# A low-rank feed-forward stage: the layer norm's scale and shift applied by ScalarE instead of VectorE, its statistics taken two sequences ahead

### What does this kernel compute?

```python
x2 = _layernorm(h, ln2_g, ln2_b)      # (h - mean) * rsqrt(var + 1e-5) * g + b
hmid = jax.nn.gelu(x2 @ fc1_U @ fc1_V + fc1_b, approximate=True)
mlp_out = hmid @ fc2_U @ fc2_V + fc2_b
...
```

### What does the change do?

The statistics (`bn_stats`, `bn_aggr`) of sequence s + 2 are taken at step 6 of sequence s instead of those of s + 1 at step 0. GpSimd computes two more small tiles, the negated mean and `shift` = -mean * rstd, for s + 2 after its two additions of s instead of before them. ScalarE then normalises with `Identity(x * rstd + shift)`, two tiles after the GELUs of step 0 and two after those of step 1; VectorE does this no longer. The two turns move from steps 3 and 4 to steps 1 and 2, and their evictions (ACT and DVE) from steps 5 and 6 to 3 and 4. `rank_in` stays at step 5; its result is taken at step 6, before the GELU of step 7, instead of at the end.

```diff
--- before.py
+++ after.py
@@ -901,9 +901,10 @@
     K = F // P
     RING, PS_RING = 4, 2
     FINISH_AT = 3
-    NORM_WITH = [0, 2]
-    TURN_AT = [3, 4]
-    RANK_AT = 5
+    APPLY_AT = [0, 1]
+    TURN_AT = [1, 2]
+    RANK_AT, RANK_TAKE_AT = 5, 6
+    STATS_AT = 6
     TAKE_AT = [min(k + LOOKAHEAD, K - 1) for k in TURN_AT]
     assert R == P
 
@@ -939,6 +940,7 @@
         var_eps = sb("var_eps", [P, TT])
         minus_half = sb("minus_half", [P, TT])
         rstd = sb("rstd", [P, TT])
+        neg_mean, shift = sb("neg_mean", [P, TT]), sb("shift", [P, TT])
         xn = sb("xn", [P, TT, D])
         xT_hi, xT_lo = sb("xT_hi", [P, FB, SEQ], F32R), sb("xT_lo", [P, FB, SEQ], F32R)
         m1, m1_hi, m1_lo = sb("m1", [P, SEQ]), sb("m1_hi", [P, SEQ], F32R), sb("m1_lo", [P, SEQ], F32R)
@@ -961,6 +963,8 @@
         moments_done = signal("moments_done", TT)
         eps_added = signal("eps_added", 1)
         rstd_done = signal("rstd_done", 1)
+        neg_mean_done = signal("neg_mean_done", 1)
+        shift_done = signal("shift_done", 1)
         xn_done = signal("xn_done", TT)
         x_added = signal("x_added", 1)
         biased = signal("biased", 1)
@@ -1033,22 +1037,29 @@
             pool.wait_ge(consts_in, 16 * CONSTS)
 
             def norm(s):
+                if s:
+                    wait(pool, xn_done, s - 1, TT)
                 wait_alone(pool, alone_pool, moments_done.sem, moments_done.at(s, TT))
                 pool.tensor_scalar(var_eps[:, :], moments[:, :, 1], LN_EPS, None, ALU.add).then_inc(eps_added.sem, 1)
+                pool.tensor_scalar(neg_mean[:, :], moments[:, :, 0], -1.0, None, ALU.mult).then_inc(neg_mean_done.sem, 1)
                 wait(pool, eps_added, s, 1)
                 pool.tensor_tensor(rstd[:, :], var_eps[:, :], minus_half[:, :], ALU.pow).then_inc(rstd_done.sem, 1)
+                wait(pool, neg_mean_done, s, 1)
+                wait(pool, rstd_done, s, 1)
+                pool.tensor_tensor(shift[:, :], neg_mean[:, :], rstd[:, :], ALU.mult).then_inc(shift_done.sem, 1)
 
             norm(0)
+            norm(1)
 
             def step(s, slot, last):
-                if not last:
-                    norm(s + 1)
                 res_loads.wait(pool, s, slot)
                 x_loads.wait(pool, s, slot)
                 pool.tensor_tensor(res[:, slot], res[:, slot], x[:, slot], ALU.add).then_inc(x_added.sem, 1)
                 wait(pool, x_added, s, 1)
                 pool.tensor_tensor(res[:, slot], res[:, slot], fc2_b_all[:, :].unsqueeze(1).broadcast_to([P, TT, D]),
                                    ALU.add).then_inc(biased.sem, 1)
+                if s + 2 < SEQS:
+                    norm(s + 2)
 
             over_sequences(pool, step)
 
@@ -1068,6 +1079,15 @@
                 act.activation(m1[:, :], ps_m1[:, :], ACT.Identity, bias=rank_bias[:, 0:1])
                 act.activation(m1_hi[:, :], ps_m1[:, :], ACT.Identity, bias=rank_bias[:, 0:1]).then_inc(m1_hi_done.sem, 1)
 
+            def normalise(s, tiles):
+                wait(act, shift_done, s, 1)
+                if s:
+                    wait(act, turned, s - 1, FB)
+                for t in tiles:
+                    act.activation(xn[:, t, :], x[:, s % 2, t, :], ACT.Identity, bias=shift[:, t:t + 1],
+                                   scale=rstd[:, t:t + 1]).then_inc(xn_done.sem, 1)
+
+            normalise(0, range(TT))
             for f in range(FB):
                 turn(0, f)
             act.wait_ge(w_ready, 5)
@@ -1082,10 +1102,13 @@
                     wait(act, hid_used, s, k + 1 - RING)
                     act.activation(hid_hi[:, k % RING, :], ps_hid[:, k % PS_RING, :], ACT.Gelu_apprx_tanh,
                                    bias=fc1_b[:, k:k + 1]).then_inc(hid_act.sem, 1)
+                    if k in APPLY_AT and not last:
+                        n = APPLY_AT.index(k)
+                        normalise(s + 1, range(2 * n, 2 * n + 2))
                     for f in range(FB):
                         if k == TAKE_AT[f] and not last:
                             turn(s + 1, f)
-                    if k == K - 1 and not last:
+                    if k == RANK_TAKE_AT and not last:
                         take_m1(s + 1)
                 wait(act, hid_used, s, K)
                 act.activation(m2_hi[:, :], ps_m2[:, :], ACT.Copy).then_inc(m2_hi_done.sem, 1)
@@ -1107,19 +1130,15 @@
                 dve.wait_ge(halves_hi, i + 1)
                 dve.tensor_tensor(flat(lo), flat(src), flat(hi), ALU.subtract).then_inc(w_ready, 1)
 
-            def norm_part(s, slot, n):
-                if n == 0:
-                    x_loads.wait(dve, s, slot)
-                    for t in range(TT):
-                        dve.bn_stats(stats[:, t, :], x[:, slot, t, :]).then_inc(stats_done.sem, 1)
-                    wait_alone(dve, alone, stats_done.sem, stats_done.at(s, TT))
-                    for t in range(TT):
-                        dve.bn_aggr(moments[:, t, :], stats[:, t, :]).then_inc(moments_done.sem, 1)
-                if n == 1:
-                    wait(dve, rstd_done, s, 1)
-                    for t in range(TT):
-                        dve.tensor_scalar(xn[:, t, :], x[:, slot, t, :], moments[:, t, 0:1], rstd[:, t:t + 1],
-                                          ALU.subtract, ALU.mult).then_inc(xn_done.sem, 1)
+            def norm_stats(s):
+                x_loads.wait(dve, s, s % 2)
+                for t in range(TT):
+                    dve.bn_stats(stats[:, t, :], x[:, s % 2, t, :]).then_inc(stats_done.sem, 1)
+                wait_alone(dve, alone, stats_done.sem, stats_done.at(s, TT))
+                if s:
+                    wait(dve, shift_done, s - 1, 1)
+                for t in range(TT):
+                    dve.bn_aggr(moments[:, t, :], stats[:, t, :]).then_inc(moments_done.sem, 1)
 
             def turn(s, f):
                 wait(dve, turn_hi, s, f + 1)
@@ -1129,11 +1148,11 @@
                 wait(dve, m1_hi_done, s, 1)
                 dve.tensor_tensor(m1_lo[:, :], m1[:, :], m1_hi[:, :], ALU.subtract).then_inc(m1_split.sem, 1)
 
-            for n in range(2):
-                norm_part(0, 0, n)
+            norm_stats(0)
             for f in range(FB):
                 turn(0, f)
             take_m1(0)
+            norm_stats(1)
 
             def finish(s, slot):
                 wait(dve, biased, s, 1)
@@ -1151,13 +1170,13 @@
                                       ALU.subtract).then_inc(hid_split.sem, 1)
                     if k == FINISH_AT and not first:
                         finish(s - 1, 1 - slot)
-                    if k in NORM_WITH and not last:
-                        norm_part(s + 1, 1 - slot, NORM_WITH.index(k))
+                    if k == STATS_AT and s + 2 < SEQS:
+                        norm_stats(s + 2)
                     for f in range(FB):
                         if k == TAKE_AT[f] and not last:
                             turn(s + 1, f)
-                if not last:
-                    take_m1(s + 1)
+                    if k == RANK_TAKE_AT and not last:
+                        take_m1(s + 1)
                 wait(dve, m2_hi_done, s, 1)
                 dve.tensor_tensor(m2_lo[:, :], ps_m2[:, :], m2_hi[:, :], ALU.subtract).then_inc(m2_split.sem, 1)
 
```

### Where does the old version spend its time?

How to read it: one execution, slowest core, us unless ns; L and a number is a source line. 1 busy time by engine, 2 the same in 40 slices (tenths; PEclk the granted TensorE clock), 3 DMA queues, 4 the chain that set the end, 5 groups by cost and what they waited for, 6 DMA issues and landing times. The chain is left out here.

```text
span 4267.9 us, 63846 instructions
## 1 busy us (share of the span) xinstructions
PE 3632.6 (85%) x23104; PEld 2840.7 (67%) x23167; DVE 2440.3 (57%) x5852; ACT 2162.5 (51%) x3750; POOL 2003.7 (47%) x1823
## 2 busy tenths in 40 slices
PE   6799999995777577758998889998989689999998
PEld 5355555553555466647777777777777578888887
DVE  2577777774666577753445544444554377345554
ACT  0355555564555466654444444544444244456654
POOL 4667677631232255523334433334433266626775
PEclk9799999997888799978999988999998899999999
DMA  4455555541212111120000000000000053434442
GB/s 77 100 118 121 119 121 121 118 98 49 74 60 69 50 45 45 35 68 1 11 21 11 11 11 11 11 16 16 11 11 6 35 188 128 57 103 141 148 157 84
DMA packets 191473, 285.26 MB, mean 67 GB/s; under 512 B 24929, under 2 KB 172456, under 8 KB 182456
## 3 DMA queue, kind: packets, MB, share of 16 engines
q1 hardware_dynamic: 173800, 211.84, 20.0%
q0 software_dynamic: 17360, 69.34, 5.3%
HBM read 189.32 MB, written 93.39 MB: 66 GB/s over the span
## 5 line engine op out<-in xcount | busy, mean ns | idle before, releaser
L717 DVE CUSTOM_DVE_ANT_0 att_masked<-att_ps_s,att_mask_wide 128x512 f32<-128x512 f32 (+3 forms) x1024 | 453.3, 484 | 135.0 <-PE att_ps_s L835 108.4
L595 ACT ACTIVATE att_weights<-att_ps_t 128x512 f32<-128x512 f32 x640 | 365.2, 597 | 203.8 <-PE att_ps_t L852 203.1
L2766 ACT ACTIVATE moe_hid<-moe_ps_hid,moe_b_col 128x512 f32<-128x512 f32 x264 | 181.5, 688 | 305.6 <-PE moe_ps_hid L85 292.9
L83 PE MATMUL moe_ps_out<-moe_w_hi,moe_hid_hi 128*128 128x256 f32 x1056 | 302.9, 287 | 30.4 <-DVE moe_hid_lo L2881 29.7
L2881 DVE TENSOR_TENSOR moe_hid_lo<-moe_hid,moe_hid_hi 128x512 fp32r<-128x512 f32 x264 | 205.6, 784 | 181.3 <-ACT moe_hid_hi L2769 180.8
L85 PE MATMUL moe_ps_out<-moe_w_hi,moe_hid_lo 128*128 128x256 f32 x1056 | 299.6, 284 | 0.0
L84 PE MATMUL moe_ps_out<-moe_w_lo,moe_hid_hi 128*128 128x256 f32 x1056 | 298.7, 283 | 0.0
L850 PE MATMUL att_ps_t<-att_q_rows,att_k_rows 98*128 98x512 bf16 (+3 forms) x1024 | 278.4, 311 | 1.2 <-ACT att_weights L595 1.2
L835 PE MATMUL att_ps_s<-att_k_rows,att_q_rows 96*128 96x512 bf16 (+3 forms) x1024 | 255.2, 311 | 16.8 <-DMA att_k_rows<-att_heads 13.9
L1407 POOL TENSOR_TENSOR ffn_sq_acc<-ffn_sq_acc,ffn_hid_sq 128x512 f32<-128x512 f32 x112 | 156.2, 1394 | 183.0 <-ACT ffn_hid_sq L1462 180.3
L2392 PE MATMUL ssm_ps_y<-ssm_u_dt,ssm_decay 128*128 128x64 f32 x1024 | 162.0, 309 | 92.3 <-DVE ssm_xn L2217 60.0
(11 more groups left out here) (394 smaller groups left out, 11519.4 us busy)
## 6 DMA issues: line engine op xcount, KB each, us to landing
att_heads<-att_head_split SPq DMA_DIRECT2D x64, 384.0 KB, 2.5
att_k_rows<-att_heads SPq DMA_DIRECT2D x192, 128.0 KB
att_q_rows<-att_heads SPq DMA_DIRECT2D x32, 384.0 KB, 4.6
h<-att_h SPq DMA_DIRECT2D x16, 512.0 KB, 6.1
att_q_rows<-att_heads SPq DMA_DIRECT2D x32, 256.0 KB, 5.5
attended<-att_xb SPq DMA_DIRECT2D x16, 512.0 KB, 3.0
mlp_x<-attended SPq DMA_DIRECT2D x16, 512.0 KB, 6.0
mlp_res<-h SPq DMA_DIRECT2D x16, 512.0 KB, 5.2
```

Source lines behind the costliest of these rows:

```text
L83: pe.matmul(out, w_hi, x_hi, start=first, stop=False, skip_group_check=shared_bank)
L595: act.activation(weights[:, n % PT_SLOTS, :], ps_t[:, n % BANKS_T, :], ACT.Exp).then_inc(exp_done, 1)
L717: done = dve.tensor_tensor_reduce(masked[:, n % 3, at:at + size], bank[:, at:at + size], mask_wide[:, SEQ - size:SEQ], 1.0, -3.0e38, ALU.a ...
L2766: act.activation(hid[:, h % RING, :], ps_hid[:, h % RING, :], ACT.Relu, bias=b1_col[:, n % 3, k:k + 1])
```

### How fast was the old version?

| What | Value |
|---|---|
| time, median of 3 runs | 4272.86 us |
| the profiled execution: time, span | 4269.69 us, 4267.9 us |
| busy over the span: PE, DVE, ACT, POOL | 85%, 57%, 51%, 47% |
| the stage's GELU instructions run from, to | 1032.4 us, 1402.3 us |
| GELU (L1080), mean of one, 128x512 | 688 ns |
| GELU rounded (L1083), mean of one, 128x512 | 682 ns |
| "lo" part (L1150) by VectorE, mean of one, 128x512 | 694 ns |
| normalising (L1121) by VectorE, mean of one, 128x256 | 1442 ns |
| residual and bias additions by GpSimd (L1048, L1050), mean of one | 2381 ns, 2362 ns |
| 48 us of the steady stage (1208 to 1256): PE, DVE, ACT, POOL busy | 36.40, 32.71, 26.14, 13.18 us |
| granted TensorE clock in those 48 us | 0.86 |

### What was expected?

Bound: TensorE's stall behind VectorE's normalising beside GpSimd's additions. A sequence falls from 24 to about 20 us, gaining near 57 us, or 24 at the lower clock; weighed equally, 40 us gives 4233 us, range 4206 to 4262.

### Faster or slower?

The kernel now needs 0.71% less time.

The changed kernel takes 4241.96 us (median of 4 runs, 4233.91 to 4243.99); the kernel before took 4273.25 us in the same comparison. The ratio is 0.9929, with a 95% interval of 0.9916 to 0.9941: 31 us, or 0.7%, faster. The prediction was 4233 us, within 4206 to 4262.

What follows compares the result with a forecast made beforehand.

Steps and rivals of the forecast that it cites:

- the stall leaves the path: Mid-sequence: TensorE's 4.63 us stall behind VectorE's normalising, plus about 2.3 us lost to the clock, goes; some 7 us.
- a new pause of about 2.6 us: Sequence boundary: evictions, GELUs and a subtraction precede the last down product, covered by 0.7 us of matmuls; 0.70 us before.
- its case for slower: Both new pauses lower the clock; additions or late x hold VectorE 1 to 2 us; about 4283 us; slower 0.07.
- the second turn waits about 2 us: After step 2, the second turn needs the first's eviction, done by VectorE after finish at step 3; about 2 us.
- The clock after the new pauses: Matmuls after a 2.6 us pause may run at the lower clock, about 2.2 us a sequence; weighed about equally with full clock.
- about 20 us: Length of one sequence at full clock after the change, from 24 us; 15 sequences gain near 57 us.
- ScalarE has room: ScalarE, busy 26.1 us in 48, can take four small normalising instructions per sequence.

### Why was the prediction right, and where it was off?

**The main cause.** The changed kernel gains 31 us (4241.96 against 4273.25 us, ratio 0.9929) because a collision went away. VectorE's four normalising instructions had run beside GpSimd's residual and bias additions of 2.4 us each, and took 5.53 us; TensorE stood still for 4.63 us behind them, fifteen times in the stage, and then ran 5 us at a granted clock of 0.50. These are the two additions of one sequence before the change:

```profile
1204.32 2.38 POOL L1048 TENSOR_TENSOR mlp_res<-mlp_res,mlp_x 128x1024 f32<-128x1024 f32 x1
...
1206.77 2.34 POOL L1050 TENSOR_TENSOR mlp_res<-mlp_res,mlp_fc_b_all 128x1024 f32<-128x1024 f32 x1
```

The normalising instructions that began at 1204.37 and 1206.8 us, just behind them, took 2.47 and 2.49 us; the two that followed took 0.40 us each. The cause is the collision and not VectorE's load: with the additions only put ahead of GpSimd's norm in the old kernel, and the normalising left on VectorE, the four took 1.38 us and the kernel 4204.37 us against 4266.59 (ratio 0.9856), twice the gain of the change. The reverse was seen too: with the load of x issued earlier in the changed kernel, an addition began 0.10 us ahead of a VectorE subtraction, which took 2.78 us instead of 0.69; the pause of 4.63 us and the fallen clock were back, and the time was 4270.3 us against 4265.39 (ratio 1.0013).

**That the stall leaves the path, some 7 us a sequence.** Right. The trace of the changed kernel has no such pause in mid-sequence, and the stage's clock, over stretches of 48 us, rose from 0.86 to between 0.93 and 1.00.

**That a new pause of about 2.6 us stands at the boundary, where 0.70 us stood.** Right in kind, and its floor right in size: it lies between 2.54 and 2.98 us in nine of fifteen boundaries, at 3.66 to 3.87 us in five, and at 4.65 us in the first, where a GpSimd addition began 0.09 us ahead of the last subtraction and that took 2.80 us. The reason given was only half. ScalarE does evict the first rank before the last GELU, and that sets 2.5 us. But VectorE's statistics at step 6 also wait for x, up to 2.77 us, in front of the same subtraction. The prediction named the arrival of x in its case for slower and left it out of the sum. With the first rank taken after the last GELU alone the kernel took 4222.99 us against 4266.59, some 14 us better than the change, and pauses of 1.85 to 3.27 us stayed; with that and the earlier load of x together it took 4198.82 us against 4265.39, some 38 us better, with the clock at 1.00.

**That the second turn waits about 2 us.** Right in cause (it waits for VectorE's eviction of the first turn, behind the additions to the output), a little large: 19.7 us in 14 waits, 1.4 us each.

**The clock after the new pauses, weighed half and half.** The prediction gave a return of the lower clock, at 2.2 us a sequence, the same weight as the full clock: 1.1 us in the mean. The measured loss is about that. After some boundary pauses matmuls ran at the lower level at once (0.79 us the first after one of 2.54 us), after another of 2.54 us the whole sequence stood at 1.00, and the stage's mean clock was 0.95 where it had been 0.86, a loss of at most 1.15 us a sequence. That it met the middle of an even weighting is luck; what decides between the two cases stays open.

**The step that failed in size.** The adding up. The prediction took 24 us a sequence, some 7 us off for the stall and its clock (4.63 and 2.3), 1.9 us back at the boundary (2.6 less 0.70) and 2 us back at the second turn, and wrote "about 20 us". These terms give about 21 us, so at full clock the gain is 3.0 us a sequence, or 45 us in 15, and not 57; with the lower clock it is 12 us and not 24. Halfway between the two lie 29 us where 40 were forecast, and 31 came. The terms agree with the trace: a sequence with the short boundary pause and the clock at 1.00 took 20.50 us. So the gain fell 9 us short of the forecast because 11 us in the forecast were this slip, and the measured time lay in the range because the range was wide enough for it.

Two smaller errors about cancel. The pauses after the change are 4.9 us a sequence where 4.6 were forecast: the boundary has 3.05 (14 pauses from 1060 to 1380 us add up to 42.8 us), the second turn 1.4, and about 0.6 is a term that the sum did not have. The prediction treated GpSimd's additions as harmless in mid-sequence once the normalising was gone, and they also block the subtractions of the hidden blocks: one took 2.90 us instead of 0.69, and 8.5 us of the 51.3 us that the down products waited are pauses behind subtractions in mid-sequence. But the pauses before the change were 5.7 us too, and not the 5.3 of the two that the prediction counted. All this is read from two traces; no run undid these terms one by one.

**That ScalarE has room.** Right: it is busy for 31 to 34 of 48 us after. But room was not enough. With only the normalising moved to ScalarE, statistics and turns as before, the kernel gained just 16 us (4250.59 against 4266.59): ScalarE waited 3.76 us for the shift in front of GELUs that TensorE needed, and TensorE 3.06 us. In the changed kernel, which takes the statistics a sequence further ahead, ScalarE has no wait for the shift between 1060 and 1380 us. It moves the turns and the first rank too, and no run changed the time of the statistics alone.

The Trainium skill has the rule behind the main cause. Its page "GPSIMD Engine Reference", section "8. Key points", says that GpSimd shares its SBUF interfaces with VectorE and contends with VectorE instructions "in a 2-port perf mode or with two SBUF inputs". By that rule, the traces agree for the subtraction of two SBUF tiles (2.78 us beside an addition of 2.34 us, 0.69 us without). The normalising has one SBUF tile as its input and so would fall under the other half of the sentence; it is slowed alike (5.53 against 1.38 us for four), but no run here shows which mode it ran in.

### What carries over to other kernels?

When an instruction takes several times what it takes elsewhere, look at what GpSimd ran in those microseconds before moving the instruction to another engine: here moving two lines on GpSimd was worth twice the change. After any change of schedule look for the next victim of a long GpSimd instruction; here additions that began about 0.1 us ahead of a subtraction, instead of behind it, cost the whole kernel about 36 us. And work given to an engine that runs in order should be placed where its inputs are ready, or it stops all that stands behind it.

### What did the runs show of the hardware?

A VectorE instruction that starts behind a GpSimd addition is not slowed in proportion: however early it starts, it ends shortly after the addition. With the load of x moved ahead, the subtraction of 128x512 that began at 1191.18 us ended at 1193.96, 0.54 us after the addition (1193.42); in the changed kernel one that began 1.66 us into an addition, at 1143.82 us, ended at 1145.10, again 0.54 us after it (1144.56). In the kernel before, the normalising of 128x256 that began at 1204.37 us ended at 1206.84, 0.14 us after the addition (1206.70). The one that starts first keeps its time and the other pays: an addition that began 0.17 us behind a subtraction took 2.74 us instead of about 2.4, while the subtraction took its usual 0.69 us. It also matters where the operands lie. The subtraction of the second rank, whose first input is in PSUM, ran in its usual time wholly inside an addition, in the changed kernel:

```profile
1183.22 2.39 POOL L1057 TENSOR_TENSOR mlp_res<-mlp_res,mlp_x 128x1024 f32<-128x1024 f32 x1
```

```profile
1183.53 0.69 DVE L1181 TENSOR_TENSOR mlp_m_lo<-mlp_ps_m,mlp_m_hi 128x512 fp32r<-128x512 f32 x1 [1.69 <-ACT mlp_m_hi L1114]
```

And an earlier landing of data made a kernel slower by about 36 us, with no more traffic, because it released GpSimd sooner: with the last subtraction moved out of the way as well, the same earlier load made the kernel faster (4198.82 us against 4222.99, each beside about 4266 us for the kernel before).
